# Key scores of a windowed attention: two groups of eight heads on two row ranges of TensorE, issued alternately

## The edit

`Q` and `K` hold heads 0 to 7 on partitions 0 to 49 and heads 8 to 15 on partitions 64 to 113. Each copy that fills them is two DMAs, one for each range; the two rows of the maxima are written to both ranges by one DMA each. A row unit takes four heads of one range, and the range alternates from unit to unit. The two key units of a block become one pair: both mask products first, then sixteen products that alternate between the ranges and the banks, and one signal at the end where there were two.

```diff
+HALF = 64
+HH = H0 // 2
-"st_ps": 8
+"st_ps": 4
-        Q = sb("Q", [ROWS + 2, H0, S], BF16)
-        K = sb("K", [ROWS + 2, H0, WIN + S], BF16)
+        Q = sb("Q", [HALF + ROWS + 2, HH, S], BF16)
+        K = sb("K", [HALF + ROWS + 2, HH, WIN + S], BF16)
...
-                    eng.dma_start(Q[2 * D0 * w:2 * D0 * w + 2 * D0, :, :],
-                                  qd[D0 * slot:D0 * slot + 2 * D0, :, :]).then_inc(sem["qk_rows"], 16)
+                    for half in range(2):
+                        at = HALF * half + 2 * D0 * w
+                        eng.dma_start(Q[at:at + 2 * D0, :, :],
+                                      qd[D0 * slot:D0 * slot + 2 * D0, HH * half:HH * half + HH, :])\
+                            .then_inc(sem["qk_rows"], 16)
...
-                    sp.dma_start(Q[ROWS + part:ROWS + part + 1, :, :], nhl[:, part, :]).then_inc(sem["max_rows"], 16)
+                    sp.dma_start(Q[ROWS + part:HALF + ROWS + part + 1:HALF, :, :], nhl[:, part, :])\
+                        .then_inc(sem["max_rows"], 16)
...
             def exps(b, first, last):
                 for k in range(first, last):
                     n = k // 2
-                    have(act, "st_ps", b, k)
+                    have(act, "st_ps", b, n)
...
             def qk_proj(b):
                 have(pe, "xnT_sb", b)
+                have(pe, "ctxT_in", b)
...
-                    t, hg = k // 4, k % 4
-                    bank = A[(k + 1) % 2]
+                t, j4, half = k // 4, (k // 2) % 2, k % 2
+                bank = A[1 - half]
...
+                r0 = HALF * half
...
-                                             Q[0:ROWS, HG * hg + h, q0:q0 + QT], K[0:ROWS, HG * hg + h, q0:q0 + KT],
+                                             Q[r0:r0 + ROWS, HG * j4 + h, q0:q0 + QT],
+                                             K[r0:r0 + ROWS, HG * j4 + h, q0:q0 + KT],
...
-            def key_scores(b, k):
-                n, half = k // 2, k % 2
-                if k == 0:
+            def key_pair(b, n):
+                if n == 0:
                     have(pe, "max_rows", b)
-                if k == 1:
                     have(pe, "max_lo", b)
-                if k >= 2:
-                    have(pe, "probs", b, k - 2)
-                bank = A[k % 2]
-                pe.matmul(bank[:, :], identb[:, :], mask_t[:, min(n, 1):min(n, 1) + 1, :].broadcast_to([P, 8, WIN]),
-                          start=True, stop=False, skip_group_check=True)
-                for h in range(8):
-                    last = pe.matmul(bank[:, WIN * h:WIN * h + WIN], K[:, 8 * half + h, WIN * n:WIN * n + KEYS],
-                                     Q[:, 8 * half + h, WIN * n:WIN * n + WIN], start=False, stop=(h == 7),
-                                     skip_group_check=True)
+                for half in range(2):
+                    if n:
+                        have(pe, "probs", b, 2 * n - 2 + half)
+                    pe.matmul(A[half][:, :], identb[:, :], mask_t[:, min(n, 1):min(n, 1) + 1, :].broadcast_to([P, HH, WIN]),
+                              start=True, stop=False, skip_group_check=True)
+                for h in range(HH):
+                    for half in range(2):
+                        rows = slice(HALF * half, HALF * half + ROWS + 2)
+                        last = pe.matmul(A[half][:, WIN * h:WIN * h + WIN], K[rows, h, WIN * n:WIN * n + KEYS],
+                                         Q[rows, h, WIN * n:WIN * n + WIN], start=False, stop=(h == HH - 1),
+                                         skip_group_check=True)
                 last.then_inc(sem["st_ps"], 1)
```

More of the change, by code:

```diff
@@ L59 @@
           "gk", "gb", "mg", "mu", "md"]
-COUNT = {"x_in": 16, "ctxT_in": 16, "ctx_in": 16, "qk_kept": 16 * 2 * (PARTS - 1), "low_kept": 32, "qk_rows": 16 * 2 * WINDOWS, "max_rows": 32, "out_st": 16,
+COUNT = {"x_in": 16, "ctxT_in": 16, "ctx_in": 16, "qk_kept": 16 * 2 * (PARTS - 1), "low_kept": 32, "qk_rows": 16 * 2 * 2 * WINDOWS, "max_rows": 32, "out_st": 16,
          "xres": 1, "xnT_ps": 1, "xnT_sb": 1, "qk_ps": 1, "qk_sb": 4, "split_r": 1, "split_mid": 1, "parts": 1,
          "v_ps": 1, "v_sb": 1, "s_ps": 8, "rowmax": 8, "maxT_ps": 1, "max_hi": 1, "max_lo": 1,
-         "st_ps": 8, "probs": 8, "pv_ps": NB, "rden": 2, "o_div": 2, "op_ps": 1, "x1": 1, "x1_kept": 1,
+         "st_ps": 4, "probs": 8, "pv_ps": NB, "rden": 2, "o_div": 2, "op_ps": 1, "x1": 1, "x1_kept": 1,
          "q1_max": 1, "q1_clip": 1, "q1_rec": 1, "q1_s": 1, "q1_inv": 1, "q1_big": 2, "q1_int": 1, "q1T_ps": 1, "q1b_ps": 1,
@@ L265, in spread_keys @@
                 if K_FROM[w] == slot:
-                    eng.dma_start(K[2 * D0 * w:2 * D0 * w + 2 * D0, :, :],
-                                  kd[D0 * slot:D0 * slot + 2 * D0, :, :]).then_inc(sem["qk_rows"], 16)
+                    for half in range(2):
+                        at = HALF * half + 2 * D0 * w
+                        eng.dma_start(K[at:at + 2 * D0, :, :],
+                                      kd[D0 * slot:D0 * slot + 2 * D0, HH * half:HH * half + HH, :])\
+                            .then_inc(sem["qk_rows"], 16)
         def wait_made(eng, sem_, steps, name):
@@ L300, in keep_pad @@
                 wait_made(sp, s_fill, FILLS, "K_empty")
-                sp.dma_start(kd[:, :, 0:WIN], K[0:PARTS * D0, :, 0:WIN]).then_inc(s_pad, 16)
+                for half in range(2):
+                    sp.dma_start(kd[:, HH * half:HH * half + HH, 0:WIN], K[0:PARTS * D0, :, 0:WIN]).then_inc(s_pad, 16)
             def keep(b, part):
@@ L654, in _ @@
             wait_made(act, s_fill, FILLS, "pad")
-            zeros = ctxT[32:ROWS + 2, None, None, 0:WIN].broadcast_to([ROWS + 2 - 32, H0, NB, WIN])
-            nc.scalar.activation(K[32:ROWS + 2, :, WIN:].rearrange("p h (n s) -> p h n s", s=WIN), zeros, ACT.Copy, bias=1.0)\
-                .then_inc(s_ones, 1)
+            for at in (32, HALF + 32):
+                end = at - 32 + ROWS + 2
+                zeros = ctxT[at:end, None, None, 0:WIN].broadcast_to([end - at, HH, NB, WIN])
+                nc.scalar.activation(K[at:end, :, WIN:].rearrange("p h (n s) -> p h n s", s=WIN), zeros, ACT.Copy, bias=1.0)\
+                    .then_inc(s_ones, 1)
             act.wait_ge(loaded["l0"], N_L0)
@@ L738, in _ @@
             setup(2, 4)
-            act.wait_ge(s_pad, 16)
-            act.wait_ge(s_ones, 1)
+            act.wait_ge(s_pad, 32)
+            act.wait_ge(s_ones, 2)
             have(act, "qk_kept", 0)
@@ L790, in qk_proj, with row_unit @@
                 pe.matmul(bank[:, S:2 * S], wk, ctxT[:, WIN:], start=True, stop=True).then_inc(sem["qk_ps"], 1)
-            def row_scores(b, first, last):
-                if first == 0:
+            def row_unit(b, k):
+                t, j4, half = k // 4, (k // 2) % 2, k % 2
+                bank = A[1 - half]
+                if k == 0:
                     have(pe, "qk_rows", b)
-                for k in range(first, last):
-                    t, hg = k // 4, k % 4
-                    bank = A[(k + 1) % 2]
-                    if k == 0:
[L800 to L806, removed]
-                              start=True, stop=False, skip_group_check=True)
[L808 to L811, removed]
-                                             Q[0:ROWS, HG * hg + h, q0:q0 + QT], K[0:ROWS, HG * hg + h, q0:q0 + KT],
-                                             start=False, stop=(h == HG - 1), skip_group_check=True)
-                    tile.then_inc(sem["s_ps"], 1)
@@ new lines, in row_unit @@
+                    have(pe, "qk_sb", b)
+                    have(pe, "probs", b - 1)
+                elif k == 1:
+                    have(pe, "v_sb", b)
+                else:
+                    have(pe, "rowmax", b, k - 2)
+                pe.matmul(bank[:, 0:HG * KT], identb[:, :], mask_s[:, t:t + 1, :].broadcast_to([P, HG, KT]),
+                          start=True, stop=False, skip_group_check=True)
+                r0 = HALF * half
+                for h in range(HG):
+                    for j in range(P // QT):
+                        q0 = P * t + QT * j
+                        tile = pe.matmul(bank[QT * j:QT * j + QT, KT * h:KT * h + KT],
+                                         Q[r0:r0 + ROWS, HG * j4 + h, q0:q0 + QT],
+                                         K[r0:r0 + ROWS, HG * j4 + h, q0:q0 + KT],
+                                         start=False, stop=(h == HG - 1), skip_group_check=True)
@@ L816, in max_rows @@
+                tile.then_inc(sem["s_ps"], 1)
             def max_rows(b):
@@ L1030, in scores @@
                     if rows is not None:
-                        row_scores(rows, k, k + 1)
+                        row_unit(rows, k)
                 scores(0)
@@ L1131, in iteration @@
                 if stage1:
-                    for k in range(2):
-                        key_scores(t, k)
+                    key_pair(t, 0)
                 if stage2:
@@ L1138, in iteration @@
                 if stage1:
```

(30 more changed lines are left out.)

## The computation

```python
HEADS, HEAD_DIM, WINDOW = 16, 8, 128
HALF = WINDOW // 2                               # blocks of 64 queries see 128 keys
scores = jnp.einsum('bhnrd,bhncd->bhnrc', qb, kc)
band = (c >= r) & (c <= r + Bk)
scores = jnp.where(valid, scores.astype(jnp.float32), neg_inf)
attn = jax.nn.softmax(scores, axis=-1)
out = jnp.einsum('bhnrc,bhncd->bhnrd', attn, vc)
```

## Baseline

| | before |
|---|---|
| time, median of 3 runs | 433.12 us (432.58 to 433.74) |
| time of the profiled execution | 433.93 us |
| span of the profiled execution | 432.2 us |
| TensorE products (PE), busy | 372.0 us (86%) |
| TensorE weight loads (PEld), busy | 285.3 us (66%) |
| VectorE (DVE), busy | 300.2 us (69%) |
| ScalarE (ACT), busy | 200.2 us (46%) |
| GpSimd (POOL), busy | 115.6 us (27%) |
| key score products, L834 | 512 products, 26.6 us busy |
| mask products of the key units, L831 | 64 products, 25.5 us busy |
| row score products, L811 | 1024 products, 23.4 us busy |
| exponentials, L557 | 64 operations, 36.9 us busy |
| share of the chain that ended last | PE 43%, DVE 20%, issue 20%, POOL 7%, DMA 4%, ACT 4% |

### Profiler output for the unedited kernel

The page is one execution under the profiler, slowest core; times in us unless marked ns, Lnnn a source line. Parts: engine busy times, 40 slices in busy tenths (PEclk is TensorE's granted clock), DMA queues, the critical chain, the costliest instruction groups (busy, mean ns, idle before and its releaser), DMA issues.

```text
span 432.2 us, 14295 instructions
## 1 busy us (share of the span) xinstructions
PE 372.0 (86%) x5508; PEld 285.3 (66%) x5508; DVE 300.2 (69%) x1031; ACT 200.2 (46%) x402; POOL 115.6 (27%) x185
## 2 busy tenths in 40 slices
PE   0967998798999999999999999999999988793497
PEld 0834686476777667766777686768676866592376
DVE  4843474968867787768777877688778676756451
ACT  4514411653474447543664357434843554353124
POOL 3532011422503250233223232315221502050205
PEclk9986799999999999999999999999999999987669
DMA  7433264061005200430024101510070000000000
GB/s 255 102 55 101 93 121 169 14 109 38 3 22 103 51 3 14 88 58 9 14 67 52 36 14 36 82 36 6 25 112 1 0 17 2 3 13 0 2 0 13
DMA packets 20527, 20.95 MB, mean 48 GB/s; under 512 B 3852, under 2 KB 18444, under 8 KB 19724
## 3 DMA queue, kind: packets, MB, share of 16 engines
q1 hardware_dynamic: 19820, 17.89, 19.0%
q10 hardware_dynamic: 672, 2.59, 2.0%
HBM read 16.09 MB, written 4.24 MB: 47 GB/s over the span
## 4 chain that ended last, share of the span: by engine, by line
PE 43%; DVE 20%; issue 20%; POOL 7%; DMA 4%; ACT 4%; DVEq 2%; SPq 1%; POOLq 0%; ACTq 0%
PE F L1021 7%; PE A L834 4%; PE A L831 4%; POOL l_rs_s L445 3%; PE M L853 3%; DVE l_xn_s L1271 3%; PE O L853 2%; PE M L989 2%; PE A L811 2%; DMA Q<-nhl 2%; PE M L990 2%; PE F L989 2%; PE F L894 2%; DMA bo_s<-in_bo 2%; PE A L806 2%
## 5 line engine op out<-in xcount | busy, mean ns | idle before, releaser
L476 POOL TENSOR_TENSOR inter<-inter,cbs 128x256 f32<-128x256 f32 x64 | 45.1, 734 | 81.5 <-ACT cbs L632 80.7
L557 ACT ACTIVATE PT<-A 128x512 f32<-128x512 f32 x64 | 36.9, 595 | 16.6 <-PE A L834 16.2
L1296 DVE TENSOR_REDUCE mx<-A 128x4 f32<-128x384 f32 x64 | 35.4, 554 | 11.9 <-PE A L811 11.5
L1021 PE MATMUL F<-md_s,inter 128*128 128x128 f32 x288 | 42.4, 282 | 0.5 <-POOL inter L476 0.5
L1021 PEld LDWEIGHTS F<-md_s,inter 128*128 128x128 f32 x288 | 37.7, 191 | 4.7 <-POOL inter L476 2.4
L442 POOL TENSOR_TENSOR l_ve_s<-l_mv_s,eps 128x2 f32<-128x2 f32 x32 | 6.3, 197 | 126.1 <-DVE l_mv_s L1266 126.1
L1271 DVE TENSOR_SCALAR l_xn_s<-x_s,l_mv_s,l_rs_s 128x128 f32<-128x128 f32 x64 | 27.5, 472 | 13.9 <-POOL l_rs_s L445 13.9
L625 ACT ACTIVATE ga<-M 128x256 f32<-128x256 f32 x48 | 18.4, 384 | 38.0 <-PE M L990 38.0
L989 PE MATMUL M<-x4T,mg_s 128*128 128x256 f32 x96 | 33.0, 427 | 0.0
L456 POOL TENSOR_TENSOR rem<-qk,parts_s 128x512 f32<-128x512 f32 x8 | 9.2, 1156 | 81.7 <-ACT qk L543 81.7
L834 PEld LDWEIGHTS A<-Q,K 50*128 50x128 bf16 x512 | 18.9, 96 | 17.2 <-issue 17.2
(11 more groups left out here) (250 smaller groups left out, 877.4 us busy)
## 6 DMA issues: line engine op xcount, KB each, us to landing
K<-kd SPq DMA_DIRECT2D x21, 160.0 KB, 4.4
Q<-qd SPq DMA_DIRECT2D x24, 128.0 KB, 5.2
qd<-parts_s SPq DMA_DIRECT2D x24, 64.0 KB, 1.5
kd<-parts_s SPq DMA_DIRECT2D x24, 64.0 KB, 1.6
x_s<-in_x SPq DMA_DIRECT2D x8, 128.0 KB, 2.1
ctxT_s<-in_ctxT SPq DMA_DIRECT2D x8, 128.0 KB, 2.1
ctxn<-in_ctx SPq DMA_DIRECT2D x8, 128.0 KB, 2.2
ctx_all<-in_ctxT SPq DMA_DIRECT2D x1, 1024.0 KB, 7.3
```

The costliest lines, as they stand in the source:

```text
L476: pool.tensor_tensor(inter[:, c, :], inter[:, c, :], cbs[:, c % 4, :], ALU.mult)\
L557: nc.scalar.activation(PT[:, n % 2, 8 * (k % 2):8 * (k % 2) + 8, :].rearrange("p h q -> p (h q)"), A[k % 2][:, :], ACT.Exp).then_inc(sem[" ...
L1021: last = pe.matmul(Y[:, P * t:P * t + P], inter[:, c, P * t:P * t + P], md[:, c, :], start=(c == 0 and t == 0), stop=(c == MC - 1), skip_g ...
L1296: v.tensor_reduce(mx[:, HG * hg:HG * hg + HG, t], A[(k + 1) % 2][:, 0:HG * KT] .rearrange("p (h c) -> p h c", c=KT), AX.X, ALU.max).then_i ...
```

## Measured

The kernel now needs 0.58% less time.

The kernel with the change took 431.3 us (median of 20 runs, 428.52 to 433.92) against 433.06 us for the kernel before beside it. The ratio, formed from the single runs and not from the two medians (which alone give 0.9959), is 0.9942, with a 95% interval of 0.9922 to 0.9962. The change is faster by 0.6%. Measured a second time the ratio was 0.9902 (0.9869 to 0.9936). The forecast was 434.3 us.

A forecast was written before the change was run, and what follows sets the result against it. In the key score stage TensorE was not the only bound: it waits for ScalarE's exponentials and tanh and for VectorE. Seven iterations (plus 0.7 us) and the start (plus 0.5 us) gave 434.3 us, between 430.3 and 437.5.

The forecast's parts named there:

- seven iterations and a start: Whole kernel: each of seven iterations loses 0.35 and gains about 0.25 us, plus 0.7 us; the start adds 0.5 us.
- price of a pair: Key scores: a pair saves about 0.4 us of TensorE's time if the row ranges run side by side, otherwise about 0.2 us.
- the single signal: Second block of an iteration: exponentials wait for the whole pair; tanh, VectorE and the product behind come 0.35 us later.
- 0.25 us gained in the last two blocks: Third and fourth block, TensorE on the path: last exponentials end only 0.2 to 0.3 us earlier, waiting for a whole pair.
- The two row ranges run side by side: Key score pair: products on both ranges overlap like a row unit's column tiles, saving about 0.4 us; taken as likelier.
- The start was to cost 0.5 us: Kernel start: six copies into `Q` issue longer than three (1.52 us), the first row unit waits for rows; plus 0.5 us.

## Looking back

### Why the prediction was wrong

It forecast 434.3 us and called the change neutral to slightly slower; measured were 431.3 us, 0.6% faster than before, and 0.9902 of the kernel before in a second measurement.

The main cause of the gain is the key score pairs of the first sequence. There no feed-forward work of another sequence runs beside them, and TensorE is busy almost without a gap from the second block's mask to the next sequence's row units. That stretch took 18.7 us in all four traces of kernels with pairs on two row ranges there, and 19.7 and 19.8 us in the two with single units in the same layout; all six had a granted clock of 0.91 in it, so the pairs are worth 1.05 us. (Before, it was 21.1 us at 0.84.) Two timed runs bear it out for the whole kernel: with the first sequence alone put back to single units the kernel took 434.26 us, 1.0006 of the kernel before (0.9981 to 1.0032), and with pairs in the first sequence alone it took 430.96 us, 0.9925 (0.9895 to 0.9955). These two are further apart than 1.05 us, and their clocks differ as well, 0.949 and 0.954 in the mean.

Point by point:

- *The sum was made of seven iterations and a start.* This is the step that failed: the prediction took the iteration with feed-forward work beside the scores as the whole kernel, and left out the first sequence, whose key units are on the path: a term put at nothing, which measured 1.05 us. Its own price of a pair, 0.4 us less, was right (a pair takes 0.87 us at full clock, 0.2 us of it for sixteen products, where two units took 1.31 us), and three pairs lie in that stretch, 1.3 us at that price.
- *In the later sequences the single signal costs what the pairs gain.* Right in kind, and close in size partly by luck. The forecast was 0.35 us lost at the second block's exponentials and 0.25 us gained in the last two blocks. Measured against the kernel before, these exponentials start 0.34 us later, the product behind ScalarE's tanh and VectorE comes 0.25 us later (4.42 against 4.17 us after the first exponentials), and from it to the feed-forward's last products the way is 0.21 us shorter. A middle sequence takes 44.88 us against 44.79 us: 0.09 us more, where 0.1 us was forecast. But against single units in the new layout the pairs start these exponentials 0.49 us later (1.96 against 1.47 us after the first block's) and cost 0.23 us a sequence, more than twice the forecast; the layout, which had no term, gave 0.15 us of it back. With the first two blocks put back to single units a sequence took 44.53 us and the kernel 429.98 us (0.9894 of before), so there the pair's order and its single signal, not TensorE's speed, hold the change back.
- *The two row ranges run side by side.* Right: sixteen weight loads start 13 ns apart; with the same order on one range they start 28 ns apart, and that kernel took 438.36 us, 1.0119 of the kernel before.
- *The layout for itself* was given no term. It takes about 0.15 us off a later sequence as long as the units are single (44.64 us against 44.79 us), and the copy of the maxima, into two rows of half the length, holds TensorE up less: 0.23 us in one sequence where it was 0.39 us. With pairs this is lost again to the wait for the exponentials.
- *The start was to cost 0.5 us.* The first row unit did come 0.82 us later in the trace, but not because it waits for the rows: ScalarE issues copies for 4.27 us where it took 1.80 us, TensorE waits 3.59 us for a row that ScalarE makes behind them, and then runs the product on it at a granted clock of 0.52. What this costs the kernel is not shown, for the clock weighs more in the work behind it. The eight row units that follow took 5.67 us at a granted clock of 1.00 with the change, 7.24 us at 0.59 before, and 7.74 us at 0.50 in the kernel with pairs in the first sequence alone, whose start is the same as the change's.

What stays open is a part of the size. By the stretches the change should gain about 0.5 us at equal clock: 1.05 us in the first sequence, seven times 0.15 us from the layout, less seven times 0.23 us (44.88 - 44.65) for the pairs. Runs of the two kernels with the same granted clock lie 0.83 to 1.53 us apart (at 0.956 the change took 430.92 us, the mean of 11 runs, and the kernel before 431.77 us, of 3 runs; at 0.945 it was 433.89 us, of 2, and 435.42 us, of 4). A straight line of time against granted clock, with one slope for both, puts 1.3 us between them (an estimate from 68 runs, 95% interval 1.0 to 1.7), and 1.1 us (0.6 to 1.6) between the change and the kernel with single units in the first sequence. The rest of the gain goes with a higher granted clock: the means were 0.955 over 26 runs with the change and 0.948 over 42 of the kernel before, and among the runs of before 0.011 of clock (0.945 to 0.956) is worth 3.65 us (435.42 to 431.77). The forecast had no term for that. But one kernel with pairs in the first sequence had a mean clock of only 0.947, so whether the pairs raise the clock, and where in the program, is not shown.

### What to carry to other kernels

A loop body is not the kernel: the first and the last pass, where the work that the engines overlap with is missing, can have bounds of their own, and a saving that is worth nothing in the loop can be gained there: here, in the first pass, 1.05 us of the 1.3 us that three pairs save at full clock (the last pass was not tested). When two units are merged to run side by side under one signal, the consumer gets the first of them later; merge where the consumer isn't what the next step waits for. Here single units in the first two blocks and pairs in the last two were 0.35 us a sequence better than pairs throughout.

### What the runs showed of the hardware

- Products on two row ranges that alternate start 13 ns apart where the same products on one range start 28 ns apart, with 50 rows, 128 columns of weights and 64 columns moved.
- Twice as many copies of half the size landed sooner: a median of 2.6 us in place of 5.2 us into `Q` and 4.4 us into `K`, for the same bytes; the time of the packets on the queue that carries them fell from 19.0% to 14.2% of the 16 engines' span, and was 14.0 to 14.6% in all six traces of kernels with the new layout, 18.9 and 19.0% in the two without. Issuing the first six copies took 4.27 us on ScalarE's queue, in place of 1.80 us for three.
- The granted clock moves the program by more than the change does: 42 runs of the kernel before went from 431.40 us at 0.956 to 437.77 us at 0.933. The same instructions, from the first row unit to the turning of the maxima, took 5.67 us at 1.00 and 7.74 us at 0.50, in two kernels whose start is the same. The Trainium skill's page "TensorE: Matmul & The Clock Gate", What's actually happening, says that the number of products that run at the lower of the two clocks differs from run to run of one kernel; the runs agree, with granted clocks from 0.945 to 0.964 for the change.
